# Attention with a separate maximum pass: value products after three and five scores in turn, maxima 35 tiles ahead

**Profiler page.** The page is one execution under the profiler, slowest core; times in us unless marked ns, Lnnn a source line. Parts: engine busy times, 40 slices in busy tenths (PEclk is TensorE's granted clock), DMA queues, the critical chain, the costliest instruction groups (busy, mean ns, idle before and its releaser), DMA issues.

```text
span 267.9 us, 5124 instructions
## 1 busy us (share of the span) xinstructions
PE 246.5 (92%) x1316; PEld 109.4 (41%) x1316; DVE 208.6 (78%) x292; ACT 180.5 (67%) x348; POOL 55.4 (21%) x112
## 2 busy tenths in 40 slices
PE   8699999999799999989999898899998999899995
PEld 2347484635334333433333332333333233233484
DVE  4899897588987888887888887898888789606066
ACT  2265765761267978878788886887878788788500
POOL 9603030002320210202112021020215422100062
PEclk9799999999858999999999999999999999999999
DMA  6859999991572461743426253662653651121355
GB/s 201 299 176 384 329 268 403 406 305 44 201 159 72 90 139 60 165 103 83 118 68 162 60 142 106 154 138 75 147 105 84 168 111 45 41 75 51 108 194 211
DMA packets 28383, 41.87 MB, mean 156 GB/s; under 512 B 3792, under 2 KB 11984, under 8 KB 28368
## 3 DMA queue, kind: packets, MB, share of 16 engines
q1 hardware_dynamic: 28368, 41.70, 54.0%
HBM read 22.32 MB, written 18.97 MB: 154 GB/s over the span
## 4 chain that ended last, share of the span: by engine, by line
PE 60%; ACT 13%; DVE 9%; DMA 8%; issue 5%; SPq 3%; DVEq 0%; ACTq 0%; POOL 0%; POOLq 0%
PE ps L710 18%; PE ps L722 18%; ACT probs L485 11%; PE ps L646 8%; DMA qs<-m_rows 7%; PE ps L735 5%; PE ps L692 5%; PE ps L666 3%; SPq L211 3%; DVE neg_max L555 3%; PE ps L639 2%; DVE xn L539 2%; DVE stats L511 1%; DMA xin<-x 1%; DVE parts L547 1%
## 5 line engine op out<-in xcount | busy, mean ns | idle before, releaser
L555 DVE TENSOR_REDUCE neg_max<-ps 128x2 f32<-128x1024 f32 x128 | 151.5, 1220 | 27.5 <-PE ps L692 27.3
L485 ACT ACTIVATE probs<-ps 128x512 f32<-128x512 f32 x256 | 135.7, 604 | 35.7 <-PE ps L710 30.2
L710 PE MATMUL ps<-qs,ks 51*128 51x512 f32 x256 | 96.6, 463 | 12.2 <-ACT probs L485 8.3
L692 PE MATMUL ps<-ks,qs 48*128 48x512 f32 x256 | 94.0, 480 | 1.9 <-DVE neg_max L555 1.7
L710 PEld LDWEIGHTS ps<-qs,ks 51*128 51x128 f32 x256 | 43.7, 190 | 79.6 <-ACT probs L485 65.3
L722 PE MATMUL ps<-probs,v_st 128*32 128x512 f32 x512 | 68.9, 611 | 0.7 <-ACT o_sb L471 0.3
L692 PEld LDWEIGHTS ps<-ks,qs 48*128 48x128 f32 x256 | 40.8, 189 | 12.9 <-DVE neg_max L555 7.4
L344 POOL TENSOR_TENSOR m_parts<-neg_max,zeros 128x16 bf16<-128x16 f32 x16 | 3.5, 221 | 156.1 <-DVE neg_max L555 156.1
L419 ACT ACTIVATE lnT<-ps,lnc 128x512 f32<-128x512 f32 x24 | 16.9, 775 | 7.2 <-PE ps L639 7.0
L722 PEld LDWEIGHTS ps<-probs,v_st 128*32 128x32 f32 x512 | 10.6, 108 | 18.8 <-ACT probs L485 12.2
L427 ACT ACTIVATE parts<-ps 128x512 fp32r<-128x512 f32 x16 | 9.6, 599 | 12.8 <-PE ps L646 9.7
(11 more groups left out here) (44 smaller groups left out, 135.8 us busy)
## 6 DMA issues: line engine op xcount, KB each, us to landing
qs<-q_rows SPq DMA_DIRECT2D x32, 192.0 KB, 3.6
ks<-k_rows SPq DMA_DIRECT2D x32, 192.0 KB, 4.6
q_rows<-parts SPq DMA_DIRECT2D x8, 512.0 KB, 5.1
k_rows<-parts SPq DMA_DIRECT2D x8, 512.0 KB, 5.1
unit_out<-o_sb SPq DMA_DIRECT2D x16, 256.0 KB, 2.1
cin<-context SPq DMA_DIRECT2D x4, 512.0 KB, 4.4
q_rows<-parts SPq DMA_DIRECT2D x8, 256.0 KB, 5.3
k_rows<-parts SPq DMA_DIRECT2D x8, 256.0 KB, 5.1
```

The source lines that it names most:

```text
L485: nc.scalar.activation(probs[:, q % 4, s % G, :], st_ps[RING["tile", m]], ACT.Exp, scale=SCALE)\
L555: nc.vector.tensor_reduce(neg_max[:, g, :, h, t], scores, AX.X, ALU.max, negate=True).then_inc(s_red, 1)
L692: r = nc.tensor.matmul(bank[:, i, :], qs[own, g, j // 2, bass.ts(t, P)], ks[own, g, j // 2, :], start=True, stop=True)
L710: nc.tensor.matmul(st_ps[RING["tile", m]], ks[own, g, j // 2, bass.ts(t, P)], qs[own, g, j // 2, :], start=True, stop=True).then_inc(s_st, 1)
```

**Timings so far.**

- time, median of 3 runs: 270.51 us (269.55 to 271.10)
- the profiled execution: its time, its span: 269.7 us, 267.9 us
- TensorE busy (share of the span): 246.5 us (92%)
- VectorE busy: 208.6 us (78%)
- ScalarE busy: 180.5 us (67%)
- granted TensorE clock, mean: 0.975

**Task.**

```python
qh = split_heads(layer_norm(x) @ w_q.T)
kh = split_heads(layer_norm(ctx) @ w_k.T)
vh = split_heads(layer_norm(ctx) @ w_v.T)
attn = softmax(einsum('bhqp,bhkp->bhqk', qh, kh) / sqrt(16), axis=-1)
out = x + merge(einsum('bhqk,bhkp->bhqp', attn, vh)) @ w_fc.T + b_fc
```

**Patch.** A round of value products stands behind the third score product (j = 2) of even quads and behind the fourth (j = 3) of odd ones, instead of behind the second of every quad, so three and five score products lie between rounds in turn. A round works on the quad one before instead of two before. Maximum products run 35 tiles ahead instead of 28; since that is odd, the half of the array that a maximum product uses is chosen the other way, so it is still the half that the score product beside it does not use. The transpose of the maxima stands at tile 8 of a unit instead of tile 10. ScalarE's copy of a unit's output stands behind the exponential of tile 2 of the next unit instead of tile 6, and its wait for a free `probs` buffer is written for the new lag.

```diff
-LEAD = 28
-LAG = 2
-MT_AT = TILES - 6
+LEAD = 35
+LAG = 1
+MT_AT = 8
+ROUND_BEHIND = (2, 3)
...
                     if s % G == 0:
-                        act.wait_ge(s_pv, QUADS * b + max(q - 3, 0 if first or q else -3))
+                        act.wait_ge(s_pv, QUADS * b + (max(q - 3, 0) if first or q >= LAG else q - 3))
                     nc.scalar.activation(probs[:, q % 4, s % G, :], st_ps[RING["tile", m]], ACT.Exp, scale=SCALE)\
                       .then_inc(s_exp, 1)
-                    if s == 4 * LAG - 2 and not (m == s and first):
+                    if s == 2 and not (m == s and first):
                         unit_output(b, g - 1) if g else unit_output(b - 1, UNITS - 1)
...
-                i = 1 - j % 2
+                i = j % 2
                 own = slice(SIDE * i, SIDE * i + ROWS)
...
-                    if j == 1 and q >= LAG:
+                    if j == ROUND_BEHIND[q % 2] and q >= LAG:
                         values_product(b, q - LAG)
-                    elif j == 1 and not first:
+                    elif j == ROUND_BEHIND[q % 2] and not first:
                         values_product(b - 1, QUADS + q - LAG)
```

**Outcome.** Slower: a run takes 5.7% more time than it did.

The changed kernel takes 286.96 us (284.44 to 289.38), the kernel before 270.81 us in four runs: ratio 1.057, interval 1.048 to 1.067. It is some 16 us slower. The profiled execution took 284.4 us, with a span of 282.6 us.

The account below looks back on a forecast made before the run. Bound: how in-order TensorE feeds ScalarE through three score banks. Terms -2.6 - 0.7 - 2.5 + 4.0 = -1.8 us, with perhaps another 0.8 us from waits at unit ends; predicted 267.9 us, range 264.0 to 272.0.

Parts of the forecast that it names:

- Seven more maximum tiles ahead of the first score cost 4.0 us.: Start of attention: that stretch goes at VectorE's pace, six reductions in 6.87 us, so 3.5 pairs cost +4.0 us.
- The low clock will move along with the first scores.: Start of attention: the low clock, 0.50 from 73 to 76 us, was expected to move with the first scores; no separate term.
- Three and five tiles between rounds give 2.6 us in the loop.: Score loop: the round hides under exponentials; reductions leave about 0.12 us of 0.26 in eight tiles; -2.6 us over 28 stretches.
- The earlier transpose takes away waits worth 2.5 us.: Unit ends: earlier transpose and unit copy should remove nine waits for the maximum rows, 2.7 us in all; -2.5 us.
- The last 35 tiles give 1.1 us, less 0.4 for the output tiles.: End of kernel: the final 35 tiles have no maxima, -1.1 us, less 0.4 where output tiles stand right behind a round.

**Why the prediction was wrong.**

The forecast was 267.9 us, a gain of about 1%; measured were 287.0 us, a loss of 5.7%. The main cause is the longer lead of the maximum products, and in it a dependence that the forecast never looked at: VectorE takes the reciprocal of the last batch's row sums behind the maxima of unit 2. The last maximum product of that unit is its batch's 48th, so with a lead of 35 it stands at score tile 12 of the batch (47 - 35), with 28 at tile 19. The sums, fetched from memory after the last unit's output copy, have not landed by then. VectorE waits 5.0 us in three waits, TensorE stands still behind its reductions, and behind two of the three the granted clock falls to 0.50 (1.2 GHz), for some 10 us in all. With that reciprocal alone moved one unit later the changed kernel took 276.5 us, 10.4 us less. With the lead back at 28 it took 272.6 us, 1.003 times the kernel before.

**"Seven more maximum tiles ahead of the first score cost 4.0 us."** Right in kind, somewhat small in size: the first exponential comes 5.0 us later behind the first phase. At the first copy of a unit's output the difference is 2.0 to 4.5 us (92.45 us with a lead of 35, 90.41 and 87.94 in two versions with 28), depending on how long the low clock at the start lasted. The step that failed is that this was taken for the whole price of the lead. The lead also moves VectorE's whole program against ScalarE's and the DMA queue's.

**"The low clock will move along with the first scores."** Not quite: its start moved by some 1.2 us and its length grew, from some 10.2 us in the kernel before to 13.7 us, though the kernels with a lead of 28 alone differ from 6.8 to 17.1 us in it. And the clock fell again later, behind the stalls, as at 186 to 192 us. With the reciprocal moved, the same stretch ran at 1.00. The Trainium skill (TensorE: Matmul & The Clock Gate, section "HAM oscillation — how this bites in real kernels") describes an engine that idles in a wait for data and starts the next work throttled. The trace agrees in that the low clock follows such an idle time, of 1.65 us at a maximum product. It differs in the moment: TensorE worked again from 183.53 us at a granted clock of 1.00, and the clock fell at about 185.5 us.

**"Three and five tiles between rounds give 2.6 us in the loop."** The step that failed is the room left by the reductions. They were taken as 4.7 us of work that can be placed anywhere in eight tiles, with 0.12 us of gain left beside them in each eight (eight tiles of 5.22 us less four reductions of 1.18 us leave 0.50 us; the forecast does not say how that became 0.12). They come in pairs of maximum products, and where a round of 1.06 us stands between the halves of a pair, VectorE idles 0.9 to 1.1 us and ScalarE 1.17 us, so eight tiles took 5.53 us instead of 5.22. With three and five tiles between rounds one of two rounds always cuts a pair, because both numbers are odd. An odd lead by itself is no help: with 35 alone in the kernel before, where each round then cuts a pair, it took 312.7 us, with 34 284.2 us. The idea itself was sound: with the second product of a pair moved ahead of the round, at a lead of 28, the kernel took 267.7 us, 4.9 us less than with cut pairs and 2.1% less than the kernel before. At a lead of 35, with the reciprocal moved, whole pairs shortened the units by 0.2 to 0.3 us, but the kernel took 279.5 us, not less than the 276.5 us with cut pairs.

**"The earlier transpose takes away waits worth 2.5 us."** The gain did not come. The waits went, but in the kernel before the one that its timeline at 150 us shows was slack:

```profile
150.70 0.50 PE L710 MATMUL ps<-qs,ks 51*128 51x512 f32 x1 [0.30 <-DMA qs<-m_rows]
```

ScalarE had exponentials in hand until 152.39 us, and at the next round it idled 0.59 us instead of the usual 0.55. The transpose at tile 8 alone made the kernel before slower, 287.1 us: there it takes a score bank between two rounds, beside the copy of a unit's output, and ScalarE idled 0.83 us at the next round instead of 0.55, and half clock took about as much again. In the changed kernel it stands right behind a round, as it did before.

**"The last 35 tiles give 1.1 us, less 0.4 for the output tiles."** They gave nothing: from the output copy in unit 14 to the last one the changed kernel takes 22.3 us for 29 tiles, the kernel before 19.0 us for 25, so 0.77 us a tile against 0.76. With an output tile right behind a round ScalarE idles 1.6 us; moved two score products away from it, in the version of 267.7 us, the last units came 1 us closer.

**What the forecast missed on the good side.** The wait for a free buffer of exponentials asked, in the second quad of each batch, for all rounds of the batch before, and so for a round that stood behind the second score product of that very quad: three waits of 1.2 us in the profile before. The new form of the wait alone gave a ratio of 0.994, and with only one quad of lag the changed kernel is free of it as well. Its units at a batch's turn lose nothing, which is how it pays for part of the cut pairs.

The sum, by the ratios to the kernel before, which was measured anew in each comparison: of 5.7%, 4.0% is the reciprocal's wait and what follows it (1.057 against 1.017; 10.4 us by the medians), 1.4% the rest of the lead (1.017 against 1.003; 3.9 us), and 0.3% everything else together. In that last part the cut pairs (4.9 to 6.6 us) stand against the relaxed wait (1.6 us) and, as far as the runs tell, the gain of the alternation, of which no run gives the price alone.

**What to carry to other kernels.**

When work is moved ahead on one engine, go through everything else in that engine's program and ask which of it now comes before its data: here one reciprocal of 0.55 us cost ten microseconds, and moving it one unit later gave them back. (Issuing the store of the sums ahead of the loads that stand before it would be another way; it was not tried.) Where an in-order engine feeds a double-buffered consumer in pairs, place long blocks between pairs and never inside one, and check the parity of every offset that shifts the pairs. A small odd job that takes a buffer of the ring has a price that depends on its place: the same transpose cost nothing visible right behind a round or one tile behind it, and 0.6 us a unit two tiles behind one, beside another copy. Try such a move alone before counting on it.

**What was not expected of the hardware.**

- In a dense loop a stall of TensorE of 1.65 us was followed by some 6.8 us at a granted clock of 0.50, one of 1.29 us by some 3.4 us; behind one of 0.42 us the clock stayed at 1.00. In the profiled executions, 5.0 us of VectorE's waiting went with 7.6 us of loss; by the medians it was 10.4 us (mean clocks of 0.958 to 0.935 with the stalls, 0.975 to 0.969 without).
- The low clock at the start of attention lasted 6.8, 10.2, 13.7 or 17.1 us in profiled executions of kernels with the same lead of 28. What decides it is not known.
- A lead of 35 instead of 34 tiles changed the time from 284.2 to 312.7 us, through its parity: rounds then cut every pair.
- Three kernels (the transpose at tile 8, the same with the relaxed wait, and whole pairs at a lead of 35) had stretches of half clock behind the last maxima, where units took 15 to 16 us instead of 11. The profiled executions of the kernel before and of the two fastest versions had none there. A fourth kernel (all rounds behind the third score product) ran at half clock from about 229 us to the end in one execution of 300.7 us. What tells them apart is not known.
